# Maxima of the first batch by matmuls with a one-hot tile, rotary rows by engine copies, and new orders of work

**Profiler page.** The page is one execution under the profiler, slowest core; times in us unless marked ns, Lnnn a source line. Parts: engine busy times, 40 slices in busy tenths (PEclk is TensorE's granted clock), DMA queues, the critical chain, the costliest instruction groups (busy, mean ns, idle before and its releaser), DMA issues.

```text
span 140.5 us, 3941 instructions; the slowest of 8 cores (137.0 to 140.5 us)
## 1 busy us (share of the span) xinstructions
PE 117.7 (84%) x1480; PEld 91.4 (65%) x1480; DVE 99.1 (71%) x274; ACT 105.0 (75%) x210; POOL 89.4 (64%) x162
## 2 busy tenths in 40 slices
PE   7868848560899969989999999999999999999900
PEld 5446625430566647647656767999699999999900
DVE  0488999995398877786342424899998787748850
ACT  4356769991358398987999999991899966999122
POOL 7895213000694569999998975475498848466732
PEclk9999999997579999999999999999999999999985
DMA  5704558985999791000000000000001000100011
GB/s 120 207 26 71 66 69 90 94 157 139 222 224 337 230 226 45 15 0 0 5 5 0 5 2 5 0 0 5 2 5 37 0 5 0 42 0 0 5 40 37
DMA packets 6004, 8.90 MB, mean 63 GB/s; under 512 B 674, under 2 KB 4514, under 8 KB 5986
## 3 DMA queue, kind: packets, MB, share of 16 engines
q1 hardware_dynamic: 5338, 7.87, 25.9%
q10 hardware_dynamic: 648, 0.79, 3.1%
HBM read 4.13 MB, written 0.52 MB: 33 GB/s over the span
## 4 chain that ended last, share of the span: by engine, by line
PE 35%; POOL 22%; DVE 18%; issue 13%; DMA 7%; ACT 2%; ACTq 1%; POOLq 0%; DVEq 0%
PE banks L620 25%; DMA wide_in<-w_up 7%; DVE xT_in L1159 7%; POOL probs L977 5%; PE avbank L745 5%; POOL wide_lo L422 5%; POOL wide_in L1022 5%; PE banks L722 3%; DVE neg_max L1067 2%; POOL v_pad L964 2%; PE banks L754 1%; DVE hid_lo L449 1%; DVE stacks L501 1%; DVE rope_products L1061 1%; POOL rstd L999 1%
## 5 line engine op out<-in xcount | busy, mean ns | idle before, releaser
L1067 DVE TENSOR_REDUCE neg_max<-banks 128x2 f32<-128x512 f32 (+1 forms) x48 | 30.4, 682 | 7.7 <-PE banks L689 7.6
L449 POOL TENSOR_TENSOR hid_lo<-wide_in,hid_hi 128x512 f16<-128x512 f32 x19 | 22.3, 1182 | 12.4 <-ACT wide_in L927 12.3
L880 ACT ACTIVATE probs<-banks 128x512 f32<-128x512 f32 x48 | 24.9, 603 | 6.9 <-PE banks L722 6.9
L926 ACT ACTIVATE hid_hi<-banks 128x512 f16<-128x512 f32 x36 | 24.0, 666 | 3.4 <-PE banks L620 3.3
L977 POOL TENSOR_SCALAR_AFFINE_SELECT probs<-probs 128x256 f32<-128x256 f32 (+1 forms) x48 | 22.8, 504 | 5.2 <-ACT probs L880 5.0
L620 PE MATMUL banks<-wide_hi,hid_lo 128*128 128x128 f16 x144 | 24.8, 219 | 0.0
L620 PE MATMUL banks<-wide_lo,hid_hi 128*128 128x128 f16 x144 | 24.8, 219 | 0.0
L620 PE MATMUL banks<-wide_hi,hid_hi 128*128 128x128 f16 x144 | 24.8, 219 | 0.0
L927 ACT ACTIVATE wide_in<-banks 128x512 f32<-128x512 f32 x36 | 24.3, 675 | 0.0
L1159 DVE SCALAR_TENSOR_TENSOR xT_in<-banks,gates,xT_in 128x128 f32<-128x128 f32 x64 | 19.6, 345 | 6.0 <-PE banks L620 3.9
L620 PE MATMUL banks<-x1T_hi,wide_hi 128*128 128x256 f16 x72 | 19.7, 273 | 0.0
(11 more groups left out here) (138 smaller groups left out, 262.2 us busy)
## 6 DMA issues: line engine op xcount, KB each, us to landing
stacks<-stacks SPq DMA_DIRECT2D x2, 1152.0 KB, 11.5
stacks<-qk SPq DMA_DIRECT2D x19, 64.0 KB
wide_in<-w_down SPq DMA_DIRECT2D x3, 384.0 KB, 15.2
wide_in<-w_up SPq DMA_DIRECT2D x2, 384.0 KB, 11.1
xT_in<-x_turned SPq DMA_DIRECT2D x4, 128.0 KB, 4.5
xT_in<-x SPq DMA_DIRECT2D x1, 512.0 KB, 12.9
wide_in<-w_up ACTq DMA_DIRECT2D x1, 384.0 KB, 10.3
out<-xT_in SPq DMA_DIRECT2D x3, 128.0 KB, 1.7
```

The source lines that it names most:

```text
L449: engine.tensor_tensor(hid[LO][:, e, :], hid_full[:, e, :], hid[HI][:, e, :], ALU.subtract).then_inc(semaphores["split_hidden"], 1)
L880: act.activation(probs[:, g, :], bank_of["score_group", n, g], ACT.Exp, scale=SCORE_SCALE).then_inc(act_exp, 1)
L926: act.activation(hid[HI][:, e, :], of, ACT.Gelu, scale=UNSCALE)
L1067: dve.tensor_reduce(maxima(n)[:, t, piece, first:first + nh], bank_of["max_group", n, g].rearrange("p (h k) -> p h k", h=nh), AX_X, ALU.ma ...
```

**Timings so far.**

| | us |
|---|---|
| median of 3 executions | 142.34 (142.34 to 142.54) |
| profiled execution | 142.53 |
| its span, slowest of 8 cores | 140.5 (cores 137.0 to 140.5) |
| TensorE matmul busy | 117.7 (84%) |
| ScalarE busy | 105.0 (75%) |
| VectorE busy | 99.1 (71%) |
| GpSimd busy | 89.4 (64%) |

**Computes.**

```python
B, T, D, NH, HD, DR = 32, 256, 128, 16, 8, 32
c_kv = x @ W_kv_down
k_rope = rotary(c_kv @ W_k_rope); q_rope = rotary(x @ W_q_rope)      # shared by all heads
q, k, v = heads(x @ W_q), heads(c_kv @ W_k_up), heads(c_kv @ W_v_up)
scores = (einsum('bqhd,bkhd->bhqk', q, k) + einsum('bqr,bkr->bqk', q_rope, k_rope)[:, None]) / sqrt(HD + DR)
w = softmax(causal(scores))
x = layernorm(x + heads_joined(w @ v) @ W_o)
cw = normalised_top2(softmax(x @ Wg))                                 # 8 experts of 128x256x128
y = sum_e cw[:, e] * (gelu(x @ Wu[e]) @ Wd[e])
x = layernorm(x + gelu(x @ W1) @ W2 + y)
```

**Patch.**

- `MAX_DIRECT = [0]`: in batch 0 no DMA lays the maxima into the stacks. Each score matmul (16 of 256 columns, 16 of 128) is followed by a second one into the same columns, whose stationary tile is a one-hot tile `selector` that picks the head's row of `max_rows`. GpSimd lays this tile out in full, 40 x 8 x 128, by a new step `make_selector`.
- `SPREAD_DMA = []`: in batches 2 and 3 VectorE or ScalarE copies the rotary rows for all heads. `rope_rows` has two buffers in place of four, so `round_rope` waits for the copies of the batch two before.
- `load_tokens` and most of `load_wide` are issued after most key and query rows; two of the six weight pieces are issued by ScalarE.
- All orders are new. Within them `split_x:1`, `add_rope:0` and `repeat_qk:0` move from GpSimd to VectorE, `round_rope:0` from VectorE to ScalarE and `copy_xT:3` from ScalarE to GpSimd.

In the diff the orders are cut to the part up to the first scores.

```diff
--- before.py
+++ after.py
@@ -63,7 +63,7 @@
 STEP_GROUPS = [[g for g, (kt, h, _) in enumerate(SCORE_GROUPS) if (kt, h // 4) == step] for step in VALUE_STEPS]
 
 V_BUFS = 3
-MAX_DIRECT = []
+MAX_DIRECT = [0]
 MAX_PIECES = [2] + [1] * (NB - 1)
 FIRST_PIECE = [sum(MAX_PIECES[:n]) for n in range(NB)]
 N_GROUPS = 12
@@ -84,123 +84,122 @@
 
 SHARED_STEPS = ["repeat_qk", "wide_lo", "split_x", "add_rope", "split_rope", "split_hidden"]
 LAST_PARTS = [1] * (NB - 1) + [NT]
-SPREAD_DMA = [2, 3]
+SPREAD_DMA = []
 SPREAD_PARTS = [4, 2, 2, 2]
 SPREAD_HEADS = [[(0, NH // 4)] if n in SPREAD_DMA else
                 [(i * NH // parts, (i + 1) * NH // parts) for i in range(parts)] for n, parts in enumerate(SPREAD_PARTS)]
 
 PE_ORDER = """
     down_project:0:0@0 keep_warm:0:0 project_rope:0:0@6 project_qk:0:0@1 down_project:1:0@5 project_v:0:0@2
-    down_project:2:0@4 project_qk:1:0@3 project_qk:2:0@0 keep_warm:0:1 project_v:1:0@6 project_v:2:0@1
-    project_rope:1:0@5 project_rope:2:0@2 max_group:0:0@4 max_group:0:1@3 max_group:0:2@0 max_group:0:3@5
-    max_group:0:4@1 max_group:0:5@4 down_project:3:0@6 transpose_max:0:0@3 project_qk:3:0@0 max_group:0:6@5
-    max_group:0:7@1 project_rope:3:0@4 max_group:0:8@6 max_group:0:9@2 max_group:0:10@3 max_group:0:11@5
-    project_v:3:0@1 max_group:1:0@0 max_group:1:1@6 max_group:1:2@2 max_group:1:3@3 transpose_max:0:1@5
-    max_group:1:4@0 score_group:0:0@6 score_group:0:1@5 max_group:1:5@2 max_group:1:6@4 max_group:1:7@3
-    max_group:1:8@0 max_group:1:9@2 max_group:1:10@6 score_group:0:2@5 score_group:0:3@4 max_group:1:11@3
-    values_step:0:0 max_group:2:0@0 max_group:2:1@5 max_group:2:2@2 score_group:0:4@4 score_group:0:5@6
-    transpose_max:1:0@3 values_step:0:1 score_group:0:6@0 score_group:0:7@4 score_group:0:8@6 values_step:0:2
...
+    down_project:2:0@4 project_rope:1:0@3 keep_warm:0:1 down_project:3:0@0 project_qk:1:0@6 project_qk:2:0@1
+    project_rope:2:0@5 project_v:1:0@2 project_qk:3:0@4 max_group:0:0@3 max_group:0:1@0 project_rope:3:0@6
+    max_group:0:2@5 max_group:0:3@2 max_group:0:4@1 project_v:2:0@3 project_v:3:0@0 max_group:0:5@5
+    max_group:0:6@3 max_group:0:7@2 max_group:0:8@1 transpose_max:0:0@5 max_group:0:9@3 max_group:0:10@2
+    score_group:0:0@5 score_group:0:1@1 score_group:0:2@3 score_group:0:3@2 score_group:0:4@6 score_group:0:5@5
+    max_group:0:11@1 values_step:0:0 max_group:1:0@4 max_group:1:1@3 max_group:1:2@2 max_group:1:3@6
+    transpose_max:0:1@1 max_group:1:4@5 max_group:1:5@4 values_step:0:1 values_step:0:2 max_group:1:6@3
+    values_step:0:3 max_group:1:7@2 max_group:1:8@6 max_group:1:9@5 max_group:1:10@4 max_group:1:11@3
+    max_group:2:0@2 max_group:2:1@6 max_group:2:2@5 max_group:2:3@4 transpose_max:1:0@3 score_group:0:6@1
...
 ACT_ORDER = """
     attn_hi:0:0 copy_xT:0:0 attn_hi:0:1 copy_ckv:0:0 copy_xT:1:0 attn_hi:0:2 copy_xT:2:0 copy_hi_qk:0:0
-    copy_ckv:1:0 stack_heads:0:2 copy_ckv:2:0 place_values:0:0 copy_xT:3:0 copy_hi_qk:1:0 copy_hi_qk:2:0
-    stack_heads:1:2 spread_rope:0:1 place_values:2:0 stack_heads:2:3 place_values:1:0 stack_heads:2:2
-    round_rope:1:0 copy_ckv:3:0 spread_rope:0:2 copy_max:0:0 copy_hi_qk:3:0 spread_rope:1:0 spread_rope:1:1
-    copy_max:0:1 spread_rope:2:0 exp_group:0:0 exp_group:0:1 wide_hi:0:0 load_wide:0:1 exp_group:0:2
-    exp_group:0:3 round_rope:3:0 exp_group:0:4 exp_group:0:5 copy_max:1:0 exp_group:0:6 exp_group:0:7
-    exp_group:0:8 exp_group:0:9 wide_scale:0:1 exp_group:0:10 wide_scale:0:2 exp_group:0:11 wide_hi:0:1
...
+    copy_ckv:1:0 round_rope:0:0 place_values:0:0 copy_ckv:2:0 spread_rope:0:1 copy_ckv:3:0 copy_hi_qk:1:0
+    round_rope:1:0 copy_hi_qk:2:0 place_values:1:0 copy_hi_qk:3:0 spread_rope:1:0 place_values:2:0
+    stack_heads:2:3 copy_max:0:0 exp_group:0:0 exp_group:0:1 load_wide:0:3 load_wide:0:4 exp_group:0:2
+    exp_group:0:3 exp_group:0:4 exp_group:0:5 spread_rope:2:0 copy_max:0:1 round_rope:3:0 spread_rope:2:1
+    copy_max:1:0 exp_group:0:6 exp_group:0:7 exp_group:0:8 wide_scale:0:0 exp_group:0:9 exp_group:0:10
+    exp_group:0:11 wide_hi:0:0 wide_scale:0:1 wide_scale:0:2 wide_scale:0:3 exp_group:1:0 exp_group:1:1
+    exp_group:1:2 exp_group:1:3 exp_group:1:4 copy_av:0:0 copy_max:2:0 place_values:3:0 exp_group:1:5
...
 DVE_ORDER = """
-    attn_lo:0:0 split_x:0:0 attn_lo:0:1 split_ckv:0:0 rotate:0:0 attn_lo:0:2 split_x:2:0 split_qk:0:0
-    split_ckv:1:0 split_ckv:2:0 round_rope:0:0 split_rope:0:0 split_qk:1:0 split_qk:2:0 spread_rope:0:0
-    rotate:1:0 spread_rope:0:3 reduce_max:0:0 reduce_max:0:1 reduce_max:0:2 reduce_max:0:3 reduce_max:0:4
-    reduce_max:0:5 split_ckv:3:0 rotate:2:0 split_rope:1:0 split_max:0:0 reduce_max:0:6 reduce_max:0:7
-    round_rope:2:0 split_qk:3:0 split_rope:2:0 reduce_max:0:8 reduce_max:0:9 reduce_max:0:10 reduce_max:0:11
-    reduce_max:1:0 reduce_max:1:1 split_max:0:1 reduce_max:1:2 rotate:3:0 reduce_max:1:3 reduce_max:1:4
-    reduce_max:1:5 reduce_max:1:6 reduce_max:1:7 reduce_max:1:8 reduce_max:1:9 reduce_max:1:10 reduce_max:1:11
...
+    attn_lo:0:0 split_x:0:0 attn_lo:0:1 split_ckv:0:0 split_x:1:0 rotate:0:0 attn_lo:0:2 add_rope:0:0
+    split_x:2:0 repeat_qk:0:0 split_qk:0:0 split_ckv:1:0 split_rope:0:0 split_ckv:2:0 rotate:1:0 spread_rope:0:3
+    spread_rope:0:0 spread_rope:0:2 split_ckv:3:0 split_qk:1:0 rotate:2:0 split_rope:1:0 split_qk:2:0
+    spread_rope:1:1 reduce_max:0:0 reduce_max:0:1 reduce_max:0:2 reduce_max:0:3 reduce_max:0:4 reduce_max:0:5
+    reduce_max:0:6 reduce_max:0:7 split_max:0:0 reduce_max:0:8 reduce_max:0:9 reduce_max:0:10 rotate:3:0
+    round_rope:2:0 split_qk:3:0 split_rope:2:0 reduce_max:0:11 reduce_max:1:0 reduce_max:1:1 reduce_max:1:2
+    reduce_max:1:3 reduce_max:1:4 reduce_max:1:5 reduce_max:1:6 reduce_max:1:7 reduce_max:1:8 reduce_max:1:9
+    reduce_max:1:10 reduce_max:1:11 split_max:0:1 reduce_max:2:0 reduce_max:2:1 reduce_max:2:2 split_max:1:0
...
 POOL_ORDER = """
-    clear_values:0:0 clear_values:1:0 clear_values:2:0 split_x:1:0 add_rope:0:0 repeat_qk:0:0 split_x:3:0
-    repeat_qk:1:0 repeat_qk:2:0 add_rope:1:0 add_rope:2:0 repeat_qk:3:0 wide_scale:0:0 add_rope:3:0
-    mask_group:0:0 mask_group:0:1 wide_lo:0:0 mask_group:0:2 mask_group:0:3 mask_group:0:4 mask_group:0:5
-    mask_group:0:6 mask_group:0:7 mask_group:0:8 mask_group:0:9 mask_group:0:10 wide_scale:0:3 mask_group:0:11
...
+    clear_values:0:0 clear_values:1:0 make_selector:0:0 copy_xT:3:0 clear_values:2:0 split_x:3:0 add_rope:1:0
+    repeat_qk:1:0 repeat_qk:2:0 add_rope:2:0 repeat_qk:3:0 mask_group:0:0 mask_group:0:1 mask_group:0:2
+    add_rope:3:0 mask_group:0:3 mask_group:0:4 mask_group:0:5 mask_group:0:6 mask_group:0:7 mask_group:0:8
+    mask_group:0:9 mask_group:0:10 mask_group:0:11 wide_lo:0:0 wide_scale:0:4 wide_scale:0:5 mask_group:1:0
+    mask_group:1:1 mask_group:1:2 mask_group:1:3 mask_group:1:4 mask_group:1:5 wide_lo:0:1 wide_lo:0:3
+    mask_group:1:6 mask_group:1:7 mask_group:1:8 mask_group:1:9 mask_group:1:10 mask_group:1:11 mask_group:2:0
...
 SP_ORDER = """
-    stack_heads:0:0 stack_heads:0:1 stack_heads:0:3 stack_heads:1:0 stack_heads:1:3 stack_heads:1:1
-    stack_heads:2:1 load_ones:0:0 stack_heads:2:0 load_tokens:0:0 stack_heads:3:2 stack_max:0:0 load_wide:0:0
-    stack_heads:3:0 stack_heads:3:1 stack_heads:3:3 stack_max:0:1 spread_rows:2:0 load_wide:0:2 load_wide:0:3
-    load_wide:0:4 load_wide:0:5 stack_max:1:0 spread_rows:3:0 stack_max:2:0 stack_max:3:0 store:0:0 store:1:0
-    store:2:0 store:3:0 store:3:1
+    stack_heads:0:2 stack_heads:0:0 stack_heads:0:1 stack_heads:0:3 stack_heads:1:0 stack_heads:1:2
+    stack_heads:1:3 stack_heads:2:0 stack_heads:2:1 stack_heads:3:0 stack_heads:3:2 stack_heads:1:1
+    stack_heads:2:2 load_ones:0:0 load_wide:0:0 load_wide:0:1 load_wide:0:2 load_wide:0:5 stack_heads:3:1
+    stack_heads:3:3 load_tokens:0:0 stack_max:1:0 stack_max:2:0 stack_max:3:0 store:0:0 store:1:0 store:2:0
+    store:3:0 store:3:1
 """
 
 
@@ -275,13 +274,13 @@
 
         rope_products = sb("rope_products", [4 * DR, 2, T])
         rope_sum = sb("rope_sum", [4 * DR, T])
-        rope_rows = sb("rope_rows", [ROPE_ROWS, NB, 2, T], F16)
+        rope_rows = sb("rope_rows", [ROPE_ROWS, 2, 2, T], F16)
         stacks = sb("stacks", [P, NB, NH, 2, T], F16)
         v_pad = sb("v_pad", [P, V_BUFS, NT, NH, 32])
 
         neg_max = sb("neg_max", [P, NB, NT, NH])
         max_rows = sb("max_rows", [LO_ROWS + NH, sum(MAX_PIECES), T], F16)
-        selector = sb("selector", [LO_ROWS + NH, NH], F16)
+        selector = sb("selector", [LO_ROWS + NH // 2, NH // 2, P], F16)
         probs = sb("probs", [P, N_GROUPS, 512])
         av_sb = sb("av_sb", [P, 2, T])
         sum_inv = sb("sum_inv", [P, NT, NH])
@@ -355,6 +354,7 @@
         dve_shared = {step: sem(f"dve_{step}") for step in SHARED_STEPS}
         pool_consts = sem("pool_consts")
         pool_pads = sem("pool_pads")
+        pool_selector = sem("pool_selector")
         pool_mask = sem("pool_mask")
 
         dve_consts = sem("dve_consts")
```

(107 more changed lines are left out.)

70 lines of the change are left out of this document (removed).

**Effect.** Change in run time: +4.1%.

The change made the kernel slower: 148.31 us (147.79 to 150.0) against 142.44 us of the kernel before on the same chip, a ratio of 1.0414 (95% interval 1.0315 to 1.0514). The profiled execution took 147.79 us, its slowest core 146.1 us, where before it was 140.5 us.

The account below looks back on a forecast made before the run. TensorE, nearly always busy from about 50 us on, was taken to set the end, so only earlier idling or half clock could go: 142.3 - 7.1 + 3.4 = 138.6 us, range 135.4 to 142.2.

Parts of the forecast that it names:

- 32 extra matmuls in batch 0: Batch 0's scores: 16 added matmuls of 256 columns and 16 of 128, 2.5 + 1.3 = 3.8 us, about 3.4 at full clock.
- 7.1 us of waiting and half clock: TensorE at batch 0's first scores: a 5.1 us DMA wait and 2.0 us of half clock behind it, both forecast to go.
- VectorE's extra work: More rotary copies, about 4 us, plus moved addition and splitting, partly before the first reduction; charged nothing in the likeliest case.
- the half clock behind the wait: TensorE busy from 36 to 40 us at granted clock 0.50, half the work done; forecast to go, saving 2.0 us.
- the wait for the DMA: First score matmuls wait 5.1 us for the DMA laying batch 0's maxima into the stacks; forecast to go.
- the forecast's sum: Whole kernel: 142.3 - 7.1 + 3.4 = 138.6 us, with VectorE's added work charged nothing.
- strongest case for a loss: Reductions start 4 us later, TensorE waits 5.1 us for VectorE, clock falls again: about 144 us; slower given 0.15.

**Why the forecast of 138.6 us was wrong.**

The forecast said that 32 extra matmuls in batch 0 cost 3.4 us, that 7.1 us of waiting and half clock go, and that VectorE's extra work costs nothing. The kernel took 148.3 us, where the one before took 142.4 us.

**The step that failed: extra matmuls priced at the rate of others.** The main cause of the loss is that the array works on another number of rows from one matmul to the next. The one-hot matmuls, which subtract the maxima, stand on 40 rows and alternate with score matmuls of 120 rows, and each of these 64 matmuls starts 0.105 us late: 64 x 0.105 = 6.7 us on top of about 2.6 us for the work itself (16 x 0.107 + 16 x 0.055). The forecast's 3.4 us were more than enough for the work and held nothing for the change of height. With the one-hot tile and the maxima filled up with zeros to 120 rows, three times as many rows for the same result, the starts are 0.11 and 0.055 us apart again and the kernel takes 143.4 us, 5 us less. With 64 rows, on the same chip, it stays at 147.6 us. With all score matmuls of a group ahead of its one-hot matmuls, which cuts the changes of height from 64 to 24 (and spoils the scores, so only its time counts), it takes 143.4 us too. In the changed kernel each load of weights starts together with its own matmul; with 120 rows it starts 0.11 us ahead of it, under the matmul before. By this reading the delay is about one weight load (95 to 100 ns) that is no longer hidden; no run tells that apart from an array that must empty first. The page TensorEngine Tiling (Array Packing) of the Trainium skill says in its section Tiling Modes, under Key Properties: "Mode switching requires drain: Changing tiling mode (not just tile) drains the TensorE". The traces are in line with it if 120 and 128 rows are one mode and 40 and 64 rows are not of it: there is a delay between 40 or 64 rows and 120, and none between 128 and 120; no run sets 40 beside 64. No wait in the profile shows this cost, because a matmul's modelled duration (0.28 us) is longer than the distance of starts with the delay in it (0.213 us); only the distance of starts shows it. The forecast had no row of two heights side by side to price it from, but the trace before held a hint at the other side of the array: where the rotary projections (32 columns of the array each) give way to a full matmul, the starts lie 0.21 us apart and not 0.11.

```profile
23.89 0.28 PE L655 MATMUL banks<-xT_lo,wa_hi 128*32 128x256 f16 x2
...
24.00 0.28 PE L655 MATMUL banks<-xT_hi,wa_lo 128*32 128x256 f16 x2
...
24.21 0.28 PE L685 MATMUL banks<-causal,ident_bf 128*128 128x256 bf16 x1
```

**The step that failed with it: the half clock goes.** The forecast had the half clock behind the wait go, for 2.0 us. It grew. In the slowest core before, the clock was 0.50 from 35 to 40 us; in the changed kernel it was 0.80 and 0.85 from 30 to 40 us, 0.67 from 45 to 50, 0.50 from 50 to 55 and 0.81 from 55 to 60 us, with TensorE counted as busy 5.00 of 5 us in each of these stretches of the changed kernel.

```profile
30.00:35.00 5.00, 5.00 (x31) 2.31 (x31) 2.63 (x7) 3.38 (x5) 2.67 (x5) 0.80 1.10 95
...
50.00:55.00 5.00, 5.00 (x25) 2.80 (x25) 1.35 (x3) 2.91 (x5) 2.42 (x4) 0.50 0.00 0
```

Ahead of both of these falls TensorE had run alternating pairs, from 27.05 to 33 us and from 44 us on. Summed over stretches up to 60 us, (1 - clock) x length comes to 8.5 us in this core and 3.4 us before; 1.7 us of the 8.5 lie between 10 and 20 us, ahead of any pair. From 20 to 60 us the sum is 5.2 to 8.4 us on every core of the changed kernel, 0 to 1.6 us with the pairs on 120 rows, and 1.6 to 5.2 us before. In the orders of before, the one-hot tile of 40 rows alone took 155.4 us, with the clock at 0.50 from 40 to 60 us; on 120 rows, behind a longer wait, the clock was back at 1.00 from 50 us on. So the change of height goes with the lower clock in both orders.

**The step that held in part: the wait for the DMA goes.** The 5.1 us wait is gone, and TensorE idles 5.5 us of the first 60 in the changed kernel's slowest core and 15.0 us before. A rough balance of the slowest cores is: 9.5 us of idle gone, 6.7 us of late starts, 2.6 us of added work and 5.1 us of clock come, together +4.9 us, of 5.6 us by the spans (an estimate: the sum for the clock counts idle time too). Part of the idle is only filled by the late starts. With the pairs on 120 rows TensorE idles 4.4 to 7.0 us between 20 and 60 us, by core, against 1.4 to 2.0 us in the changed kernel and 7.5 to 10.9 us before, so the late starts and the clock gave back less than their sum. And the wait does not go by the one-hot tile alone. Put into the orders of before, on 120 rows, it only moved: TensorE then waited 4.9 us for GpSimd, whose list there scales a late piece of the weights before its first mask. In the new orders, which put the masks of batch 0 ahead of the weights, that wait is not there; the forecast's sum did not look at what stood next behind the DMA.

**VectorE's extra work.** The forecast charged nothing for it, and its strongest case for a loss, 144 us, was that the later reductions make TensorE wait 5 us. The first reduction did start 4.4 us later (21.6 us against 17.3 us), but TensorE's longest wait for a reduction was 0.7 us. That case named the right sign with the wrong cause.

**What is left with 120 rows, about 1 us over the kernel before and 4.8 us over the forecast, is not settled.** In the profiled execution of that kernel the spans of the cores go from 137.1 to 142.3 us, and the fastest is the one core whose clock was 1.00 all the way to 120 us (spans, then windows of that core and of the slowest: us, then busy us of TensorE, its weight loads, VectorE, ScalarE and GpSimd with instructions in brackets, then the granted clock, DMA share and GB/s):

```profile
core 2: 137.1 us, clock 0.983
...
core 6: 142.3 us, clock 0.946
```

```profile
8.00:14.00 6.00, 3.69 (x50) 2.44 (x49) 5.91 (x14) 4.30 (x12) 3.54 (x10) 1.00 0.15 41
14.00:20.00 6.00, 5.96 (x93) 4.45 (x90) 5.91 (x12) 5.34 (x12) 3.81 (x5) 1.00 0.39 70
```

```profile
8.00:14.00 6.00, 2.99 (x38) 1.62 (x37) 5.67 (x11) 3.67 (x11) 3.69 (x9) 0.74 0.15 39
14.00:20.00 6.00, 6.00 (x59) 4.42 (x58) 4.72 (x9) 3.89 (x10) 1.86 (x3) 0.69 0.17 40
```

That execution took 144.05 us at a slowest span of 142.3 us, so a span of 137.1 us would go with a time of about 139 us, by estimate. That it is near the forecast says little: before the change, too, the fastest core took 137.0 us and the slowest 140.5 us, so against the fastest core before nothing is gained. The slowest core waited 1.2 us twice for VectorE's splits between 9 and 12 us, the other core 0.3 and 0.9 us, and the slowest one lost clock behind it. That moving splits to VectorE is the reason was read from these traces and not tried in a run. A run that gave most of the rotary copies of batches 2 and 3 back to the DMA could not test VectorE's load, since TensorE then waited 14.5 us for those transfers (162.2 us in all).

**What to carry to other kernels.**

Before a small matmul is slipped between large ones, compare the heights of their operands: a contraction of 40 or 64 rows between contractions of 120 costs a delay at each change, which can be larger than the small matmul itself, and zeros up to the neighbour's height, or all small ones together where the result allows it, take most of it away. Read TensorE by the distance of starts and by matmuls per stretch, not by its busy time, which rose by 14 us here. When a wait is taken away, read which step stands next in every engine's list and what that step waits for, before the whole wait is booked as gain.

**What the runs showed of the hardware.**

- A change between 40 or 64 rows and 120 rows delays the next matmul by 0.105 us at full clock, whether it has 128 or 256 columns (starts 0.213 us apart at 256 columns against 0.107, and 0.160 at 128 against 0.055); at half clock the distances are 0.325 us (0.213 + 0.11) and 0.22 us (0.107 + 0.11), so the delay is about the same in time. Between 128 and 120 rows there is none (starts 0.11 us apart at 256 columns). The Trainium skill states in TensorE: Matmul & The Clock Gate, section LDWEIGHTS (loading the stationary operand), that the load's time depends on the columns and not on the rows; the trace agrees to 5 ns (95 ns for 40 rows, 100 ns for 120), so a lower operand saves next to nothing there.
- With the one-hot tile of 40 rows in the orders of before, the granted clock was 0.50 from 45 to 60 us while the profile counted TensorE as busy 5.00 of every 5 us. It had fallen behind a wait of 3.2 us, and alternating pairs of 40 and 120 rows followed.
